# Gathers from turn 11 into 16 places, scatters in their own turn, and attention a turn sooner in a routed block

**Profile.** One profiled execution on the slowest core, in us unless ns is written; L12 is line 12 of the kernel. 1 busy time (PEld: TensorE's weight loads), 2 busy tenths in 40 slices (PEclk: granted clock), 3 DMA queues, 4 the chain that ended last, 5 costly groups with the idle time before them and its releaser, 6 DMA issues.

```text
span 383.1 us, 8476 instructions
## 1 busy us (share of the span) xinstructions
PE 310.5 (81%) x2317; PEld 280.0 (73%) x2317; DVE 225.5 (59%) x829; ACT 140.9 (37%) x407; POOL 214.2 (56%) x209
## 2 busy tenths in 40 slices
PE   1617999999977899998743888999897799799960
PEld 1416988999965788886632776878677699799960
DVE  5781567222473898985695559898847832332213
ACT  2363474434423323222640332323237434344320
POOL 3216477467786856573238287777533277776440
PEclk9999999999989999999985899999999899999995
DMA  7735587667672313132039332313233665977725
GB/s 196 139 140 173 152 245 245 194 191 230 215 238 82 106 52 91 51 92 84 21 133 293 101 95 63 94 59 97 62 104 113 198 197 173 294 236 216 216 64 164
DMA packets 43019, 56.59 MB, mean 148 GB/s; under 512 B 6296, under 2 KB 37280, under 8 KB 42976
## 3 DMA queue, kind: packets, MB, share of 16 engines
q1 hardware_dynamic: 36544, 41.09, 37.0%
q0 software_dynamic: 4992, 10.23, 8.7%
q10 hardware_dynamic: 1440, 4.72, 3.2%
HBM read 44.75 MB, written 11.27 MB: 146 GB/s over the span
## 4 chain that ended last, share of the span: by engine, by line
PE 56%; DVE 13%; POOL 12%; issue 6%; DMA 6%; ACT 4%; SPq 1%; ACTq 0%; POOLq 0%; DVEq 0%
PE bank L594 26%; PE bank L632 13%; PE bank L664 6%; POOL kv L478 5%; POOL xs L445 4%; POOL y_scr L455 3%; PE bank L540 2%; PE bank L645 2%; DVE xn L937 2%; PE bank L616 2%; ACT rows L783 2%; DMA consts_sb<-consts 2%; DVE at_lane L1036 1%; DMA y_scr<-y_sb,row_i 1%; DMA w_up<-in_L_ffn_w_dram 1%
## 5 line engine op out<-in xcount | busy, mean ns | idle before, releaser
L594 PE MATMUL bank<-xs_t,w_up 128*128 x1104 | 153.4, 290 | 13.4 <-issue 9.9
L594 PEld LDWEIGHTS bank<-xs_t,w_up 128*128 128x128 f32 x1104 | 139.4, 199 | 22.1 <-issue 16.3
L455 POOL DMA_INDIRECT y_scr<-y_sb,row_i x92 | 90.9, 988 | 73.5 <-ACT y_sb L810 59.8
L1084 DVE TENSOR_TENSOR hid<-silu,bank 128x384 f32<-128x384 f32 x92 | 50.8, 552 | 89.6 <-PE bank L594 87.1
L445 POOL DMA_INDIRECT xs<-rows_scr,row_from x64 | 63.5, 992 | 39.5 <-issue 23.0
L632 PE MATMUL bank<-w_sb,hid 128*128 x552 | 78.6, 279 | 4.0 <-DVE own L1159 2.0
L632 PEld LDWEIGHTS bank<-w_sb,hid 128*128 128x128 f32 x552 | 69.5, 193 | 6.1 <-issue 5.1
L797 ACT ACTIVATE silu<-bank 128x384 f32<-128x384 f32 x92 | 45.2, 491 | 68.9 <-PE bank L594 66.4
L810 ACT ACTIVATE y_sb<-bank 128x128 f32<-128x128 f32 x92 | 25.5, 277 | 48.7 <-PE bank L632 47.1
L664 PE MATMUL bank<-kv,consts_sb 128*128 128x288 f32 x128 | 37.7, 417 | 4.2 <-POOL kv L478 3.9
L478 POOL TENSOR_TENSOR kv<-qk,v 128x1152 f32<-128x1152 f32 x16 | 34.9, 2181 | 1.6 <-ACT qk L824 1.3
(11 more groups left out here) (111 smaller groups left out, 308.0 us busy)
## 6 DMA issues: line engine op xcount, KB each, us to landing
w_up<-in_L_ffn_w_dram SPq DMA_DIRECT2D x184, 176.0 KB
rows_scr<-rows ACTq DMA_DIRECT2D x8, 512.0 KB, 2.6
back<-y_scr SPq DMA_DIRECT2D x14, 256.0 KB, 3.7
y_scr<-y_sb,row_i POOLq DMA_INDIRECT x92
x_sb<-in_L_attn_x_dram SPq DMA_DIRECT2D x4, 256.0 KB, 4.6
w_sb<-in_L_ffn_w_dram SPq DMA_DIRECT2D x2, 512.0 KB, 8.3
xs<-rows_scr,row_from POOLq DMA_INDIRECT x64, 3.6
out_dram<-x_sb SPq DMA_DIRECT2D x8, 128.0 KB, 2.1
```

Source lines behind the costliest of these rows:

```text
L455: g.indirect_dma_start(y_scr[b], bass.IndirectOffsetOnAxis(ap=row_i[:, b, j:j + 1], axis=0), y_sb[:, b, j, :], None).then_inc(y_out[b], 16)
L594: ins = pe.matmul(up_bank[:, c * P:(c + 1) * P], w_up[:, n % W_RING, w, c * P:(c + 1) * P], xs_t[:, bass.ds(tile[i], 1), :], start=True, s ...
L1084: v.tensor_tensor(hid[:, n % 2, :], silu[:, n % 2, :], UP3[:, 0:HC * P], ALU.mult).then_inc(S["hid_ok"], 1)
```

**Old kernel.**

- median of 3 runs: 385.61 us (384.52 to 387.76)
- profiled execution: 384.99 us, span 383.1 us
- TensorE busy (PE): 310.5 us, 81% of the span
- VectorE (DVE), GpSimd (POOL), ScalarE (ACT) busy: 225.5, 214.2, 140.9 us
- TensorE busy from 100 to 120 us (start of the first attention): 15.38 of 20 us
- TensorE busy from 190 to 210 us (border of the rounds): 7.84 of 20 us
- TensorE busy from 220 to 240, 240 to 260 us (attention in round 1): 16.86, 19.40 of 20 us
- TensorE's wait for qk at L654: 4.3 us, 2 times, longest 2.2
- TensorE's wait for pair_ids at L569: 6.3 us, 2 times, longest 3.2

**Reference program.**

```python
x = x + 0.5 * ffn(layernorm(x))      # round 0: 8 experts, hidden 352, the 2 best of each token
x = x + attention(layernorm(x))      # 16 heads of 8, rope, relu(q), relu(k), running sums over k*v
x = x + 0.5 * ffn(layernorm(x))      # round 1: the same experts

# ffn: scores = softmax(x @ gate.T); sel = top_k(scores + bias, 2)
# the token-expert pairs, sorted by expert, are scaled by their score, and for each expert
#   out = (silu(xe @ w1[e]) * (xe @ w3[e])) @ w2[e]
# each token adds its two rows.
```

**Change tried.** The ring of gathered tiles grows from 8 to 16. Gathers are counted in tiles instead of turns, and in round 0 those of sample 1 go one a turn from turn 11 to turn 26 (before: from turn 17 to turn 32). Turn i issues the scatter of result i - 1, which is made in that turn, instead of that of result i - 2. The first attention begins in turn 28 instead of 29, that of round 1 in turn -1 instead of 0. In the opening, the last two routing steps of sample 0 stand behind the second normalisation and the logits of sample 1.

```diff
@@ -39,7 +39,7 @@
 H, HD = 16, 8
 VW = HD + 1
 LN_EPS, DEN_EPS, THETA = 1e-5, 1e-6, 10000.0
-RING = 8
+RING = 16
 LEAD = 6
 W_RING = 4
 PAIRS = TOPK * TB
@@ -96,9 +96,10 @@
 CHOOSE_A, CHOOSE_B, CHOOSE_C, PLACE_A, PLACE_B, PLACE_C, PLACE_D, PLACE_E, PLACE_F, PLACE_G = range(10)
 STAGES = ROUTE + PLACE_G + 1
 ALONE = (NORMALISE_2,)
-SECOND = 0
+SECOND = -1
+SECOND_ROUTED = 10
 AHEAD = 1
-BACK = 5
+BACK = 4
 
 
 def plan():
@@ -110,7 +111,7 @@
     def fetch(upto):
 
         nonlocal fetched
-        upto = min(upto, routed * NT)
+        upto = min(upto, routed * TILES)
         if upto > fetched:
             order.append(("fetch", fetched, upto))
             fetched = upto
@@ -127,6 +128,13 @@
                 route(BATCH + b, k - ROUTE)
             else:
                 order.append(("stage", b, k))
+
+    def tiles_fetched(r, i):
+
+        s, j = divmod(i + LEAD + 1, NT)
+        needed = min(s * TILES + min(j, TILES), BATCH * TILES)
+        ahead = min(TILES + i - SECOND_ROUTED, BATCH * TILES) if r == 0 and i > SECOND_ROUTED else 0
+        return r * BATCH * TILES + max(needed, ahead)
 
     def turns(r, beside):
         for i in range(-2, RUN + 1):
@@ -137,7 +145,7 @@
             for step in beside.get((i + 1, 0), ()):
                 step()
             order.append(("down", r, i))
-            fetch(min(r * RUN + i + LEAD + 1, (r + 1) * RUN))
+            fetch(tiles_fetched(r, i))
 
     def attention(b, k, beside, at):
 
@@ -153,9 +161,11 @@
     order += [("logits", 0, 0), ("logits", 0, 1)]
     route(0, CHOOSE_A)
     order += [("normalise", 1, 0)]
-    for step in range(CHOOSE_B, PLACE_G + 1):
+    for step in range(CHOOSE_B, PLACE_E + 1):
         route(0, step)
     order += [("normalise", 1, 1), ("logits", 1, 0), ("logits", 1, 1)]
+    for step in (PLACE_F, PLACE_G):
+        route(0, step)
     route(1, CHOOSE_A)
     fetch(LEAD)
 
@@ -170,7 +180,7 @@
             stages(1, COMBINE, COMBINE + AHEAD)
             begun = COMBINE + AHEAD
         k += 1
-    fetch(RUN + LEAD)
+    fetch(BATCH * TILES + LEAD)
 
     beside = {}
     attention(1, begun, beside, range(SECOND, NT))
@@ -431,12 +441,9 @@
 
             def fetch(n0, n1):
 
-                for n in range(n0, n1):
-                    s, j = divmod(n, NT)
+                for m in range(n0, n1):
+                    s, j = divmod(m, TILES)
                     b = s % BATCH
-                    if j >= TILES:
-                        continue
-                    m = s * TILES + j
                     if j == 0:
                         g.wait_ge(S["row_ok"], s + 1)
                         g.wait_ge(rows_out[b], 16 * 2 * (s // BATCH + 1))
@@ -456,10 +463,8 @@
                                      y_sb[:, b, j, :], None).then_inc(y_out[b], 16)
 
             def turn(r, i):
-                if i >= 2:
-                    spread_y(r * RUN + i - 2)
-                if i == RUN:
-                    spread_y(r * RUN + RUN - 1)
+                if i >= 1:
+                    spread_y(r * RUN + i - 1)
 
             def rope_sum(b, c):
                 n = b * TB + c
```

**Forecast.** TensorE was taken to bound turns beside attention and most plain ones, with GpSimd's strict order setting the pace in two places where the change acts. Sum: 385.6 - 3.5 + 4.5 + 1 - 1 = 386.6 us, range 380 to 392.

**Outcome.** Slower: a run takes 3.0% more time than it did.

The changed kernel takes 397.45 us (median of 4 runs, 395.11 to 400.41) beside 386.69 us for the kernel before (now also 4 runs, 384.52 to 388.12): a ratio of 1.0296, 95% interval 1.0247 to 1.0346. It is about 11 us slower. Times are medians of all runs and ratios compare the fast runs alone, so that a ratio can differ a little from the quotient of two medians.

The account below looks back on a forecast made before the run.

Parts of the forecast that it names:

- Scatter and kv in round 1: Round 1's attention: scatter, gather and kv wait for the turn's down product; 0.65 to 0.75 us per chunk, about 4.5 lost.
- Start of the first attention: Round 0's attention start: no gather ahead of the roots; about 3 us gained, and 0.5 us at the first kv.
- Border of the rounds: Between rounds: routing a turn earlier, but lane comparison and next step before the last product; about 2 us lost, 1 regained.
- Opening: Kernel's opening: normalisation and logits fill a wait for pair_ids of up to 3.2 us; about 1 us gained.

**Why the prediction of no change was wrong.**

The main cause of the loss is the scatter in its own turn: put back alone in the changed kernel, it brought the time from 1.0296 to 1.0072 of the kernel before, about 8.7 of the 11 us; made alone in the kernel before, it cost 2.4%. The second cause is the first attention's start in turn 28: put back alone to turn 29, the ratio fell to 1.0190, about 4 us. With that start kept and only the weights of turn 28 moved ahead of the read-back in the SyncE queue it fell as far, to 1.0178. The two causes overlap little, and the remaining parts of the change gain about 2 us: with the scatter and the attention's turn both put back the kernel took 384.76 us beside 386.63 (ratio 0.9937).

- **Scatter and kv in round 1: mechanism right, size too small.** The prediction had scatter, gather and kv (the product of keys and values) wait in GpSimd's order for the down product of the same turn, at 0.65 to 0.75 us in each of seven chunks; its 4.5 us are the lower end of that, the upper is 5.3. The order is as said: GpSimd stands 1.08 us ahead of the scatter, where it stood 0.16. But later kv start 7.26 us apart instead of 6.3 to 6.5, which is 0.8 us each, and the first two are 9.36 instead of 7.88 us apart. From the first kv of round 1 to the last it took 52.9 us, beside 46.6 before and 45.5 with the scatter put back in those turns alone: 6.3 us more than before, not 4.5. A cost of the scatter outside this attention had no term. Whether it had one in the changed kernel is not settled: with the scatter put back in those turns alone the ratio was 1.0127, put back everywhere 1.0072, and the intervals overlap. Made alone in the kernel before, it also brought the first kv of round 0 from 120.61 to 124.50 us.

- **Start of the first attention: this step failed.** It forecast a gain of 3.5 us, because gathers would no longer stand ahead of the reciprocal roots. They still did: with a scatter beside each, the gathers of sample 1 start 2.58 us apart, while a turn of TensorE takes about 2.2 us, so GpSimd fell behind. The last gather ran at 107.55 us and the first root at 109.83, beside 109.89 before; ahead of the second root stood, in place of a gather, a scatter that waited 1.85 us for its result. And what bounds this start was looked for on GpSimd alone. The SyncE queue was not followed: with attention a turn sooner, the weights of turn 28 moved behind a read-back that can go out only when the last scatter of sample 0 has landed. The read-back went out at 100.60 us (99.66 before), TensorE stood 5.98 us for its weights, and the first kv came at 120.67 us, where it had been 120.61. The plain turn taken out ahead of attention thus became a stall, and the turn was still to be done behind it. The same stall, 3.48 us, came in round 1, for which the sum had no term: from turn 27 to turn 28 of round 1 the shift against the kernel before grew by 3.7 us.

- **Border of the rounds: the loss was to be 2 us, of which 1 comes back; the shift was 4.2 us.** Two more routing steps before the last product were foreseen. But the sum took off 2.4 us since routing would begin a turn sooner in time. It did not, as attention itself had not begun sooner; without that term the same sum gives 4.4 us. From the last kv of round 0 to the first silu of round 1 the shift grew from 0.63 to 4.82 us; with the attention's start put back alone it grew by 0.6 us only. Nor did the 1 us come back: attention's earlier start in round 1 won 3.2 us up to its first kv and gave back 3.0 behind its last.

- **Opening: about as foreseen, with a rough size.** 1 us was forecast. The wait for pair_ids there, 3.1 us, is gone, but 2.2 us of waiting for gathers came in its place. Turn 27 came 1.17 us earlier in the trace of the changed kernel; in the traces of all six kernels that have this opening it lies between 2.6 us earlier and 0.5 us later than before.

The forecast of 386.6 us thus held a gain of 3.5 us that did not come, a loss of 6.3 us taken as 4.5, a border that took its credit from the same absent gain, and no term for the stall in round 1.

**What to carry to other kernels.**

When work is moved a turn sooner, follow every queue that holds both its input and the next turn's weights: here a load that waited for data held up all loads behind it, even those that could have gone. On an engine that works in order, as GpSimd did here, an instruction put in ahead of its data delays everything behind it; compare the time at which its operand is written with the time at which the engine comes free. And if the start of a stage is bound by when a transfer lands, starting it a turn sooner in the program can turn a turn of work into a wait.

**What the runs showed of the hardware.**

An indirect scatter's record on GpSimd is about 0.97 us with a gap of 0.30 to the next, but that is not when its data is there: the last scatter of round 0 has its record from 203.33 to 204.42 us, and the read-back that waits for it goes out at 205.72 us; the chain of waits puts the landing at 205.71, 2.38 us behind the start of the record. The Trainium skill ("Perfetto Trace Analysis", DMA Instruction — SWDGE (GPSIMD)) says that this record ends with the descriptors and not with the data; this trace agrees. Read the landing from whoever waits for it.

TensorE's stall of 5.98 us, from 102.05 to 108.04 us, cost more than its length. The twelve up products behind it took 2.92 us; those of the turn before had taken 1.66. Busy time by stretch, changed kernel (stretch, its length, busy us of PE, PEld, DVE, ACT, POOL, then granted clock as a share, DMA share, GB/s):

```profile
104.00:106.00 2.00, 0.00 (x0) 0.00 (x0) 1.72 (x6) 0.00 (x0) 1.65 (x2) 0.70 1.04 398
106.00:108.00 2.00, 0.00 (x0) 0.00 (x0) 1.90 (x11) 0.00 (x0) 1.44 (x2) 0.50 0.99 325
108.00:110.00 2.00, 1.96 (x9) 1.97 (x10) 1.10 (x4) 0.28 (x1) 1.67 (x3) 0.50 0.99 312
...
112.00:114.00 2.00, 1.54 (x15) 1.38 (x14) 1.93 (x11) 0.77 (x2) 1.24 (x2) 1.00 0.64 181
```

The granted clock fell within the stall: it is 0.70 in the mean from 104 to 106 us and 0.50, the lower level of 1.2 GHz, from 106 to 110 us. TensorE was busy again from 108.04 us, and from 112 us the clock is whole.
